# Cross-attention: low parts of the context on VectorE in halves, VectorE's batch list rearranged, value weights split in the first batch

## The chip, the cores and the metric

One core of one Trainium2 chip runs the whole program. The metric is the device time of one execution in microseconds (us), the median of several executions of the same program.

## The reference, cut to what matters

A decoder layer on x (16 batches, 224 tokens, 512 wide): self-attention, cross-attention to a context (16, 750, 512), then a quantised feed-forward. Only the cross-attention is touched:

```python
def _L0_xattn_ref(query, key, Wq, Wk, Wv):
    Q = jnp.einsum('bsd,ed->bse', query, Wq)
    K = jnp.einsum('bsd,ed->bse', key, Wk)
    V = jnp.einsum('bsd,ed->bse', key, Wv)
    alpha = jnp.einsum('bqd,bkd->bqk', Q, K)
    alpha = jax.nn.softmax(alpha, axis=2)
    return jnp.einsum('bqk,bkd->bqd', alpha, V)
...
x = x + _L0_xattn_ref(_layernorm(x, axis=-1), ctx_1024, L0_xattn_Wq, L0_xattn_Wk, L0_xattn_Wv)
```

## The kernel before

Three stages follow one another: self-attention, cross-attention (`cross_attention`, in the trace from about 660 to 1201 us), feed-forward. A barrier lies between them. The query and key weights are folded into one matrix ahead of the stage; the value weights are applied after the attention (`project_out`).

Each factor of a product is split in a high part, rounded to the type fp32r by ScalarE, and a low part, the difference. A product is three passes of matmuls (high x high, low x high, high x low; `product`, L1316). So each batch needs high and low parts of y transposed (`yt`), of the query (`qt`), of the context in both layouts (`ctx_t_hi`, `ctx_t_lo`: 128 partitions x 3000; `ctx_hi`, `ctx_lo`: 125 x 3072), of the probabilities transposed (`pt`) and of the attended context (`ut`). Most low parts are one VectorE subtraction of the high part from a PSUM bank. The two of the context are subtractions between two SBUF tensors, on POOL (L1054, L1059), and the first batch's `ctx_t_lo` is shared by POOL and VectorE (L1164).

Each engine runs its own list for a batch b, written out by hand, and semaphores join the lists:

- TensorE: scores(b), transposes of y(b+1), project_out(b-1), transposes of the probabilities (b), query of b+1, attend(b). attend(b) waits for all of pt_lo(b) (`pt_ready`) and for `ctx_ready`.
- ScalarE: ut high (b-1), context_high(b), exponentials of the first 112 tokens, y high (b+1), exponentials of the rest, context_t_high(b+1), pt high (b), query high (b+1).
- VectorE: ut low (b-1), maxima, layernorm statistics of b+2, maxima, y low, residual(b-1) as project_out finishes, reciprocal_sums(b) (its first instruction, L1234, adds two SBUF columns), layernorm(b+2), pt low (b), query low (b+1), and `ternary`, which quantises a piece of the feed-forward's weights.
- POOL: context_low(b), seven small instructions for the layernorm's reciprocal root, context_t_low(b+1).
- SP (all loads and stores): x_in(b+2), context_t(b+1) once the low part of b is done, x_res(b), a weight piece, the signs of the last piece, context(b+1), x2 store.

`body(-1)` and `body(0)` are a start-up. There the value weights are loaded ahead of the batches and split at the end of `body(-1)`: `value_w_hi` on ScalarE (L1144) and `value_w_lo` on VectorE (L1169), each in front of the engine's work for batch 0.

## Time and profile before

| | |
|---|---|
| device time, 3 runs | 1544.51, 1545.49, 1549.44 us; median 1545.49 |
| the profiled execution, first to last instruction | 1543.9 us |
| TensorE busy | 1412.4 us (91%) |
| VectorE busy | 1045.2 us (68%) |
| ScalarE busy | 785.3 us (51%) |
| POOL busy | 671.0 us (43%) |
| mean granted clock of TensorE | 0.972 of full speed |

The only time of the profiled execution itself is its span; the median of the runs lies 1.6 us above it. Busy shares are means over three stages with different limits, so they do not say what one stage waits for.

### The profile page before, as it was taken

The page shows a single profiled execution, that of the slowest core. Times are in us where ns is not written, and L with a number is a line of the kernel's source. Part 1 is how long each engine was busy: PE and PEld are TensorE (multiplying, and loading weights), DVE is VectorE, ACT ScalarE, POOL GpSimd, SP SyncE. Part 2 cuts the span into 40 slices and gives each one's busy share as a digit, 9 for nine tenths or more (in the row PEclk, how much of TensorE's full clock was granted, in tenths as well). Part 3 has the DMA queues.
Part 4 walks back from the last instruction along what each step waited for, and adds up shares of the span by engine and source line. Part 5 has one row for each costly group of instructions (what it writes and reads, how often), then busy time and mean ns, then how long its engine had stood idle before and what let it go on. Part 6 is the DMA issues. An engine that isn't in the chain of part 4 may idle for free. (4 is left out here: it accounts for less than half of the span.)

```text
span 1543.9 us, 29929 instructions
## 1 busy us (share of the span) xinstructions
PE 1412.4 (91%) x10322; PEld 1123.6 (73%) x10322; DVE 1045.2 (68%) x1986; ACT 785.3 (51%) x2035; POOL 671.0 (43%) x735
## 2 busy tenths in 40 slices
PE   5899999999999998858999999999999699999998
PEld 4788888888788886547989989899888255555553
DVE  5777777777777776336665556656664688898895
ACT  3555656665565566324333443333432476676764
POOL 3666666666666665225544555445542111111110
PEclk9999999999999999978999999999999899999999
DMA  6666666666666666275566555665552621211211
GB/s 200 158 158 157 156 149 155 155 155 156 155 155 155 155 150 163 85 203 140 173 190 205 158 156 179 194 193 153 166 171 64 221 74 61 76 67 61 82 61 42
DMA packets 110032, 220.32 MB, mean 143 GB/s; under 512 B 12496, under 2 KB 43712, under 8 KB 109984
## 3 DMA queue, kind: packets, MB, share of 16 engines
q1 hardware_dynamic: 109984, 219.70, 50.8%
q8 instruction: 28, 0.46, 0.1%
q14 instruction: 20, 0.16, 0.0%
HBM read 132.61 MB, written 28.31 MB: 104 GB/s over the span
## 5 line engine op out<-in xcount | busy, mean ns | idle before, releaser
L1059 POOL TENSOR_TENSOR ca_ctx_lo<-ca_ctx_raw,ca_ctx_hi 125x3072 fp32r<-125x3072 f32 x16 | 110.6, 6912 | 240.7 <-ACT ca_ctx_hi L1121 240.7
L349 ACT ACTIVATE sa_probs<-sa_scores,sa_neg_max 112x224 f32<-112x224 f32 x256 | 119.2, 466 | 161.5 <-DVE sa_neg_max L478 161.5
L282 POOL TENSOR_TENSOR sa_probs<-sa_probs,sa_rsums 112x896 f32<-112x896 f32 x64 | 114.3, 1787 | 96.1 <-DVE sa_rsums L483 96.1
L272 POOL TENSOR_TENSOR sa_swapped<-sa_swapped,sa_sin 128x448 f32<-128x448 f32 x64 | 75.6, 1182 | 153.2 <-DVE sa_swapped L466 153.1
L1316 PE MATMUL ca_bank<-ca_pt_hi,ca_ctx_hi 125*128 125x224 f32 x384 | 111.0, 289 | 30.3 <-DVE ca_pt_lo L1242 30.3
L487 DVE COPY sa_probs_t<-sa_turned 112x336 f32<-112x336 f32 x128 | 64.2, 502 | 104.3 <-PE sa_turned L668 104.3
L1594 ACT ACTIVATE ff_gate<-ff_gate_psum,ff_scale_gate 128x512 f32<-128x512 f32 x112 | 74.3, 688 | 102.4 <-PE ff_gate_psum L1791 94.9
L42 POOL TENSOR_TENSOR tile_tmp<-tile_mean_var,tile_newton 128x1 f32<-128x1 f32 x28 | 5.4, 192 | 271.0 <-DVE tile_mean_var L1638 260.5
L1791 PE MATMUL ff_gate_psum<-ff_gate_w,ff_y_t 128*128 128x512 bf16 x448 | 116.4, 383 | 4.4 <-DMA ff_up_w<-w_ternary 4.4
L1797 PE MATMUL ff_up_psum<-ff_up_w,ff_y_t 128*128 128x512 bf16 x448 | 115.9, 381 | 0.0
L1054 POOL TENSOR_TENSOR ca_ctx_t_lo<-ca_ctx_t_raw,ca_ctx_t_hi 128x3000 fp32r<-128x3000 f32 (+1 forms) x16 | 106.1, 6632 | 18.5 <-ACT ca_ctx_t_hi L1117 18.5
L1316 PE MATMUL ca_bank<-ca_pt_lo,ca_ctx_hi 125*128 125x224 f32 x384 | 109.1, 284 | 0.0
L1316 PE MATMUL ca_bank<-ca_pt_hi,ca_ctx_lo 125*128 125x224 f32 x384 | 108.7, 283 | 0.0
L1816 PE MATMUL ff_down_psum<-ff_down_w,ff_h_t 128*128 128x512 bf16 x448 | 104.0, 386 | 1.5 <-ACT ff_h_t L1603 1.5
L668 PE MATMUL sa_turned<-identity,sa_probs 112*112 112x112 f32 x768 | 96.6, 262 | 7.8 <-POOL sa_probs L283 4.5
L1316 PEld LDWEIGHTS ca_bank<-ca_pt_hi,ca_ctx_hi 125*128 125x128 f32 x384 | 77.4, 202 | 33.2 <-DVE ca_pt_lo L1242 33.2
L1676 DVE SCALAR_TENSOR_TENSOR ff_h<-ff_up_psum,ff_scale_up,ff_gate 128x512 f32<-128x512 f32 x112 | 83.6, 747 | 21.8 <-PE ff_up_psum L1797 14.1
L1089 ACT CAST ca_ut_hi<-ca_bank 128x448 fp32r<-128x448 f32 x32 | 17.1, 533 | 154.3 <-PE ca_bank L1316 154.3
L351 ACT ACTIVATE sa_probs<-sa_scores,sa_neg_max 112x112 f32<-112x112 f32 x256 | 95.2, 372 | 0.0
L668 PEld LDWEIGHTS sa_turned<-identity,sa_probs 112*112 112x112 f32 x768 | 80.5, 134 | 20.2 <-POOL sa_probs L283 4.9
L1316 PE MATMUL ca_bank<-ca_ctx_t_hi,ca_qt_hi 128*112 128x376 f32 (+1 forms) x256 | 85.3, 333 | 2.1 <-DVE ca_qt_lo L1217 2.1
L1316 PE MATMUL ca_bank<-ca_ctx_t_lo,ca_qt_hi 128*112 128x376 f32 (+1 forms) x256 | 85.6, 334 | 0.0
(181 smaller groups left out, 4467.4 us busy)
## 6 DMA issues: line engine op xcount, KB each, us to landing
sa_stacked<-sa_parts SPq DMA_DIRECT2D x512, 112.0 KB, 2.3
ca_ctx_t_raw<-in_context_t SPq DMA_DIRECT2D x16, 1500.0 KB, 14.4
ca_ctx_raw<-in_context SPq DMA_DIRECT2D x16, 1500.0 KB
sa_w_raw<-in_w_pieces SPq DMA_DIRECT2D x16, 768.0 KB, 5.2
ca_w_piece<-in_w_pieces SPq DMA_DIRECT2D x16, 768.0 KB, 10.2
x_in<-in_x SPq DMA_DIRECT2D x16, 448.0 KB, 3.9
sa_x_res<-in_x SPq DMA_DIRECT2D x16, 448.0 KB, 4.8
x<-sa_x_out SPq DMA_DIRECT2D x16, 448.0 KB, 5.8
```

The source lines that it names most:

```text
L272: nc.gpsimd.tensor_tensor(swapped[c % 2][:], swapped[c % 2][:], sin[:], ALU.mult).then_inc(rope_product, 1)
L282: nc.gpsimd.tensor_tensor(probs[gp][:, :, 0:2 * T], probs[gp][:, :, 0:2 * T], late, ALU.mult)
L349: nc.scalar.activation(probs[gp][:, h, 0:2 * T], scores[0:T, h, 0:2 * T], ACT.Exp, bias=neg_max[gp][:, G + h:G + h + 1], accum_out=sums[gp ...
L351: last = nc.scalar.activation(probs[gp][:, h, 2 * T:3 * T], scores[0:T, h, 2 * T:3 * T], ACT.Exp, bias=neg_max[gp][:, h:h + 1], accum_out= ...
L668: last = nc.tensor.transpose(turned[h % 2][0:T, n * T:(n + 1) * T], probs[gp][:, h, at:at + T], identity[0:T, 0:T])
L1054: nc.gpsimd.tensor_tensor(ctx_t_lo[:, chunks, :], ctx_t_raw[:, chunks, :], ctx_t_hi[:, chunks, :].bitcast(F32), ALU.subtract).then_inc(ctx ...
L1059: nc.gpsimd.tensor_tensor(ctx_lo[:], ctx_raw[:], ctx_hi[:].bitcast(F32), ALU.subtract).then_inc(ctx_ready, 1)
L1316: last = mm(out, left(i, c), right(j, c), start=(c == 0 and k == 0), stop=(c == chunks - 1 and k == 2))
L1676: nc.vector.scalar_tensor_tensor(h[p][:, c * 512:(c + 1) * 512], up_psum[c % 2][:], scale_up[p][:], gate[c % 2][:], ALU.mult, ALU.mult).th ...
L1791: last = mm(gate_psum[c % 2][:], y_t[p][:, k, :], gate_w[:, k, c * 512:(c + 1) * 512], start=(k == 0), stop=(k == KC - 1))
L1797: last = mm(up_psum[c % 2][:], y_t[p][:, k, :], up_w[:, k, c * 512:(c + 1) * 512], start=(k == 0), stop=(k == KC - 1))
L1816: last = mm(down_psum[:], h_t[:, k, :], down_w[:, k, :], start=(k == 0), stop=(k == FC - 1))
```

## The change

The low parts of the context leave POOL. VectorE computes them, each in two halves: two of `ctx_lo(b)` between the maxima, two of `ctx_t_lo(b+1)` around the residual and the statistics. ScalarE's high parts, SP's loads and their semaphores are cut in the same halves. In VectorE's list reciprocal_sums and layernorm move behind pt low. The value weights are loaded in `body(0)` behind the first weight piece and split at the end of batch 0. The one matmul for the weights' mean (`w_sum`) moves behind the first transposes of y. SP, ScalarE and VectorE, cut to the core:

```diff
         def _(sp):
-            load_context_t(sp, 0)
-            load_context(sp, 0)
-            sp.dma_start(value_w_raw[:], w_v_t.rearrange("(c p) n -> p c n", p=128)).then_inc(value_w_loaded, 16)
+            for n in range(2):
+                load_context_t(sp, 0, n)
+            for n in range(2):
+                load_context(sp, 0, n)
...
                 if ahead:
-                    if static and b == 0:
-                        sp.wait_ge(ctx_t_first, 1)
-                    sp.wait_ge(ctx_t_ready, b + 1)
-                    load_context_t(sp, b + 1)
+                    for n in range(2):
+                        sp.wait_ge(ctx_t_ready, 2 * b + n + 1)
+                        load_context_t(sp, b + 1, n)
...
+                if static and b == 0:
+                    sp.dma_start(value_w_raw[:], w_v_t.rearrange("(c p) n -> p c n", p=128)).then_inc(value_w_loaded, 16)
                 if ahead:
-                    sp.wait_ge(ctx_ready, b + 1)
-                    load_context(sp, b + 1)
+                    for n in range(2):
+                        sp.wait_ge(ctx_ready, 2 * b + n + 1)
+                        load_context(sp, b + 1, n)
...
             def context_t_high(b):
-                act.wait_ge(ctx_t_loaded, 16 * b + 16)
-                nc.scalar.copy(ctx_t_hi[:], ctx_t_raw[:]).then_inc(ctx_t_hi_ready, 1)
+                for n in range(2):
+                    act.wait_ge(ctx_t_loaded[n], 16 * b + 16)
+                    if not (isinstance(b, int) and b == 0):
+                        act.wait_ge(scores_psum, 2 * b)
+                    nc.scalar.copy(ctx_t_hi[:, t_half[n], :], ctx_t_raw[:, t_half[n], :]).then_inc(ctx_t_hi_ready, 1)
...
+            def context_t_low(b, n):
+                dve.wait_ge(ctx_t_hi_ready, 2 * b + n + 1)
+                nc.vector.tensor_tensor(ctx_t_lo[:, t_half[n], :], ctx_t_raw[:, t_half[n], :],
+                                        ctx_t_hi[:, t_half[n], :].bitcast(F32), ALU.subtract).then_inc(ctx_t_ready, 1)
...
                 if here:
+                    context_low(b, 0)
                     maxima(b, 0)
-                if ahead2:
-                    statistics(b + 2, p)
-                    dve.wait_ge(bn_step, 2 * b + 4)
-                if here:
+                    context_low(b, 1)
                     maxima(b, 1)
-                if ahead2:
-                    aggregate(p)
                 if ahead:
                     turn_y(b + 1)
+                if static and b == -1:
+                    weight_limits()
+                if ahead:
+                    context_t_low(b + 1, 0)
                 if before:
                     residual(b - 1, 1 - p)
-                if here:
-                    reciprocal_sums(b, p)
-                if static and b == -1:
-                    context_t_low()
-                if ahead2 and here:
-                    layernorm(b + 2, p)
+                if ahead2:
+                    statistics(b + 2, p)
+                    dve.wait_ge(bn_step, 2 * b + 4)
+                if ahead:
+                    context_t_low(b + 1, 1)
+                if ahead2:
+                    aggregate(p)
                 if here:
                     turn_probs(b)
                 if ahead:
-                    halves(qt_banks, qt, qt_ready, qt_hi_ready, 2 * b + 2)
+                    half_low(qt_banks, qt, qt_ready, qt_hi_ready, 2 * b + 2, 0)
+                if here:
+                    reciprocal_sums(b, p)
+                if ahead2 and here:
+                    layernorm(b + 2, p)
+                if ahead:
+                    half_low(qt_banks, qt, qt_ready, qt_hi_ready, 2 * b + 2, 1)
                 if static and b == -1:
                     layernorm(1, 1)
-                    value_low()
                 if here:
                     ternary(b, p)
+                if static and b == 0:
+                    value_low()
```

POOL loses `context_low` and `context_t_low` and keeps `reciprocal_std`. `context_low(b, n)`, `context_high` and the SP helpers are cut in the same way as the pair shown.

## Rows read from the trace of the kernel before

**Rows 1.** Busy time by engine (x instructions), granted clock, DMA share, GB/s; batches 1 to 14

```profile
719.96:1163.55 443.59, 419.65 (x2971) 397.39 (x2970) 267.84 (x428) 169.69 (x266) 215.25 (x119) 0.98 0.58 174
```

**Rows 2.** Waits of 719 to 1164 us: waiter, releaser, total us, times, longest

```profile
PE ca_bank L1316 <- DVE ca_pt_lo L1242: 23.9, 14, 1.8
```

**Rows 3.** Timeline of TensorE in batch 5: start us, us, idle before

```profile
848.32 0.34 PE L1316 MATMUL ca_bank<-ca_ctx_t_hi,ca_qt_hi 128*112 128x376 f32 x1
...
869.30 0.27 PE L1316 MATMUL ca_bank<-ca_yt_hi,folded_lo 128*128 128x224 f32 x1
869.40 0.27 PE L1316 MATMUL ca_bank<-ca_yt_lo,folded_hi 128*128 128x224 f32 x1
871.48 0.37 PE L1316 MATMUL ca_bank<-ca_pt_hi,ca_ctx_hi 125*128 125x224 f32 x1 [1.80 <-DVE ca_pt_lo L1242]
...
879.61 0.34 PE L1316 MATMUL ca_bank<-ca_ctx_t_hi,ca_qt_hi 128*112 128x376 f32 x1
```

**Rows 4.** Timeline of the other engines in batch 5

```profile
848.95 2.77 ACT L1121 CAST ca_ctx_hi<-ca_ctx_raw 125x3072 fp32r<-125x3072 f32 x1
...
856.80 1.00 DVE L1225 TENSOR_REDUCE ca_half_max<-ca_bank 112x1 f32<-112x376 f32 x2 [1.74 <-PE ca_bank L1316]
...
859.14 2.70 ACT L1117 CAST ca_ctx_t_hi<-ca_ctx_t_raw 128x3000 fp32r<-128x3000 f32 x1
...
861.91 6.75 POOL L1054 TENSOR_TENSOR ca_ctx_t_lo<-ca_ctx_t_raw,ca_ctx_t_hi 128x3000 fp32r<-128x3000 f32 x1 [0.89 <-ACT ca_ctx_t_hi L1117]
...
863.05 0.75 DVE L1255 SCALAR_TENSOR_TENSOR ca_x_out<-ca_bank,ca_rsum,ca_x_res 112x512 f32<-112x512 f32 x1 [1.92 <-PE ca_bank L1316]
863.47 1.41 ACT L1110 CAST ca_pt_hi<-ca_bank 125x448 fp32r<-125x448 f32 x3 [1.64 <-PE ca_bank L1358]
863.72 4.96 DVE L1234 TENSOR_TENSOR ca_total<-ca_sums 112x2 f32<-112x2 f32 x1
...
869.74 1.68 DVE L1242 TENSOR_TENSOR ca_pt_lo<-ca_bank,ca_pt_hi 125x448 fp32r<-125x448 f32 x3
```

**Rows 5.** VectorE's groups of 719 to 1164 us: busy us, mean ns, idle before

```profile
L1234 DVE TENSOR_TENSOR ca_total<-ca_sums 112x2 f32<-112x2 f32 x14 | 69.2, 4944 | 0.0
...
L1192 DVE BATCH_NORM_STATS2 bn<-x_in 112x6 f32<-112x512 f32 x26 | 16.7, 685 | 0.0
```

**Rows 6.** VectorE: the half of the start-up, and L1234 of the last batch

```profile
L1164 DVE TENSOR_TENSOR ca_ctx_t_lo<-ca_ctx_t_raw,ca_ctx_t_hi 128x1500 fp32r<-128x1500 f32 x1 | 1.7, 1722 | 4.9 <-ACT ca_ctx_t_hi L1117 4.9
...
1178.17 0.15 DVE L1234 TENSOR_TENSOR ca_total<-ca_sums 112x2 f32<-112x2 f32 x1
```

**Rows 7.** attend(4) and attend(14) on TensorE, and the stretch behind attend(4)

```profile
838.55 0.37 PE L1316 MATMUL ca_bank<-ca_pt_hi,ca_ctx_hi 125*128 125x224 f32 x1 [1.75 <-DVE ca_pt_lo L1242]
...
840.00:844.00 4.00, 4.00 (x24) 4.00 (x23) 2.74 (x5) 0.00 (x0) 0.00 (x0) 0.57 1.03 277
...
1155.40 0.37 PE L1316 MATMUL ca_bank<-ca_pt_hi,ca_ctx_hi 125*128 125x224 f32 x1 [0.82 <-DVE ca_pt_lo L1242]
```

**Rows 8.** Timeline of the start-up, all engines (SPq is SP's issue of DMAs)

```profile
661.43 8.57 SPq L982 DMA_DIRECT2D ca_value_w_raw<-in_w_v_t  x1
...
669.59 4.95 POOL L1054 TENSOR_TENSOR ca_ctx_t_lo<-ca_ctx_t_raw,ca_ctx_t_hi 128x1500 fp32r<-128x1500 f32 x1 [3.70 <-ACT ca_ctx_t_hi L1117]
...
674.63 0.40 PE L1316 MATMUL ca_bank<-ca_ctx_t_hi,ca_qt_hi 128*112 128x376 f32 x1 [2.08 <-DVE ca_qt_lo L1217]
...
687.55 1.90 ACT L1144 CAST ca_value_w_hi<-ca_value_w_raw 128x2048 fp32r<-128x2048 f32 x1 [14.43 <-DMA ca_value_w_raw<-in_w_v_t]
...
696.69 2.83 PE L1358 MATMUL ca_bank<-identity,ca_probs 112*125 112x112 f32 x12 [12.83 <-ACT ca_probs L1102]
...
701.22 7.31 DVE L1202 TENSOR_SCALAR y<-x_in,mean_var,rstd 112x512 f32<-112x512 f32 x2 [2.12 <-POOL rstd L1049]
...
710.18 0.39 PE L1316 MATMUL ca_bank<-ca_pt_hi,ca_ctx_hi 125*128 125x224 f32 x1 [4.93 <-DVE ca_pt_lo L1242]
```

**Rows 9.** DMA issues: KB each, median us from issue to landing

```profile
ca_ctx_t_raw<-in_context_t SPq DMA_DIRECT2D x16, 1500.0 KB, 14.4
```

More of the change, by code:

```diff
@@ L894, in cross_attention @@
         bank = [psum(f"bank{n}", [128, 512]) for n in range(8)]
+        t_half = [slice(0, KC // 2), slice(KC // 2, KC)]
+        half = [slice(0, NK // 2), slice(NK // 2, NK)]
         out_banks, yt_banks, pt_banks, qt_banks = (4, 5), (6, 7), (6, 7, 0), (1, 2)
-        w_sum = bank[1]
+        w_sum = bank[3]
         tile_loaded = sem("tile_loaded")
@@ L1114, in context_t_high @@
             def context_t_high(b):
-                act.wait_ge(ctx_t_loaded, 16 * b + 16)
-                nc.scalar.copy(ctx_t_hi[:], ctx_t_raw[:]).then_inc(ctx_t_hi_ready, 1)
-            def context_high(b):
-                act.wait_ge(ctx_loaded, 16 * b + 16)
-                nc.scalar.copy(ctx_hi[:], ctx_raw[:]).then_inc(ctx_hi_ready, 1)
+                for n in range(2):
[3 more added lines that the diff above has]
+                    nc.scalar.copy(ctx_t_hi[:, t_half[n], :], ctx_t_raw[:, t_half[n], :]).then_inc(ctx_t_hi_ready, 1)
+            def context_high(b):
+                for n in range(2):
+                    act.wait_ge(ctx_loaded[n], 16 * b + 16)
+                    if not (isinstance(b, int) and b == 0):
+                        act.wait_ge(ut_psum, 2 * b)
+                    nc.scalar.copy(ctx_hi[:, half[n], :], ctx_raw[:, half[n], :]).then_inc(ctx_hi_ready, 1)
             def body(b, parity=None):
@@ L1211, in turn_y, with half_low @@
                                             ALU.subtract).then_inc(yt_ready, 1)
[L1213 to L1220 removed]
+            def half_low(source, target, ready, hi_ready, count, n):
+                dve.wait_ge(hi_ready, count + n + 1)
+                nc.vector.tensor_tensor(target[1][:, 2 * n:2 * n + 2, :],
+                                        bank[source[n]][:, 0:2 * S].rearrange("p (c q) -> p c q", c=2),
+                                        target[0][:, 2 * n:2 * n + 2, :].bitcast(F32),
+                                        ALU.subtract).then_inc(ready, 1)
             def maxima(b, t):
@@ L1269, in body @@
                 if before:
-                    halves(out_banks, ut, ut_ready, ut_hi_ready, 2 * b - 2)
+                    for n in range(2):
+                        half_low(out_banks, ut, ut_ready, ut_hi_ready, 2 * b - 2, n)
                 if static and b == B:
@@ L1276, in body @@
                 if here:
+                    context_low(b, 0)
                     maxima(b, 0)
+                    context_low(b, 1)
+                    maxima(b, 1)
+                if ahead:
+                    turn_y(b + 1)
+                if static and b == -1:
+                    weight_limits()
+                if ahead:
+                    context_t_low(b + 1, 0)
+                if before:
+                    residual(b - 1, 1 - p)
                 if ahead2:
@@ L1280, in body @@
                     dve.wait_ge(bn_step, 2 * b + 4)
-                if here:
-                    maxima(b, 1)
+                if ahead:
+                    context_t_low(b + 1, 1)
                 if ahead2:
                     aggregate(p)
-                if ahead:
-                    turn_y(b + 1)
-                if before:
-                    residual(b - 1, 1 - p)
-                if here:
-                    reciprocal_sums(b, p)
-                if static and b == -1:
-                    context_t_low()
-                if ahead2 and here:
-                    layernorm(b + 2, p)
                 if here:
@@ L1383, in attend @@
                         last.then_inc(ut_psum, 1)
-            pe.wait_ge(ones_ready, 1)
-            mm(w_sum[:, 0:3], ones[:], w_total[:], start=True, stop=True).then_inc(w_sum_psum, 1)
-            pe.wait_ge(w_limit_step, 1)
             def body(b, parity=None):
@@ L1396, in body @@
                     turn_y(b + 1)
+                if static and b == -1:
+                    pe.wait_ge(ones_ready, 1)
+                    mm(w_sum[:, 0:3], ones[:], w_total[:], start=True, stop=True).then_inc(w_sum_psum, 1)
                 if before:
```

54 lines of the change are left out of this document (16 added, 38 removed).

## The prediction

> **What bounds the kernel now.** I read the busy time by stage first. In batches 1 to 14 TensorE is busy for 419.65 of 443.59 us [rows 1]: the stage is TensorE's, and what can be won there is the 23.9 us in which it idles. The view of waits gives all of these to one wait: 14 times, at most 1.8 us, attend waits for pt_lo [rows 2]. No wait of this stretch names ctx_lo or ctx_t_lo, so POOL's work is not waited for directly. The timeline of batch 5 says why pt_lo is late [rows 3, 4]. The third pt_hi is ready at 863.47 + 1.41 = 864.88, but VectorE begins pt_lo only at 869.74, because L1234, an addition of two columns, holds it from 863.72 to 868.68. That is to the hundredth until POOL's ctx_t_lo ends (861.91 + 6.75 = 868.66). L1234 takes 4944 ns on the mean of 14 batches [rows 5] and 0.15 us in the last one, where POOL has no such instruction left [rows 6]. So the stall comes from the encounter of the two engines, not from the addition. Two other places matter: the granted clock falls to half behind some of these gaps [rows 7], and in the start-up TensorE idles 12.83 and 4.93 us [rows 8].
>
> **Price of one batch's gap.** The last query matmul starts at 869.40 and attend at 871.48; the two query matmuls in front start 0.10 apart, so the gap is worth 2.08 - 0.10 = 1.98. Batch 5, from scores at 848.32 to scores at 879.61, takes 31.29 [rows 3]; without the gap 29.31.
>
> **The change in batches 1 to 14.** I count from the start of scores(b), 848.32 in batch 5. TensorE without a gap ends the query at 869.50, so it wants pt_lo at 21.2. The new VectorE list must deliver it by then.
> - A half subtraction: 1.72 us for 1500 elements, the row of the same shape on VectorE [rows 6]; 1536 elements by proportion 1.76. Four are 6.96 per batch. From below nothing beats this row. From above a half at POOL's pace is 6.75 / 2 = 3.4 [rows 4]. I take 1.72, the same engine and shape.
> - A half of ScalarE's high part: half of 2.70 and a little, 1.4 [rows 4]. The list of ScalarE keeps its order.
> - The two ctx_lo halves go into idle time: the second maxima start at 8.5 and had 1.74 us of idle in front of them [rows 4]. Half 0 waits for ScalarE's first half at 0.6 + 1.4 = 2.0 and ends at 3.8; half 1 follows the first maxima and is done at about 7.3. Cost nothing, as long as the maxima stay at 8.5. If that cover were gone, the exponentials and all below would move back by the overlap.
> - ctx_t_lo half 0: ScalarE starts at 10.8 (859.14), so 12.2 to 14.0. Residual: first half to 14.8, second when project_out ends at 14.7 (863.05) and so to 15.5 (0.75 each). Statistics 2 x 0.685, to 16.85 [rows 5]. ctx_t_lo half 1 to 18.6. Two aggregates at 0.15 each, priced as the small L1234 [rows 6], to 18.9. pt_lo, three in 1.68, to 20.6; pt_hi has been ready since 16.6.
> - That is 0.6 us before TensorE's 21.2. The gap goes; the margin is thin but counts only steps that have a row. The longer bound of 3.4 for both ctx_t_lo halves would give pt_lo at 23.9, a gap of 2.7 instead of 1.98.
> - What is late next: reciprocal_sums and layernorm now run behind pt_lo, query low and ternary behind them. pt_lo used to end at 23.1 (871.42 [rows 4]) and ends 2.5 earlier; what is put behind it is at most 1.7 (layernorm's two instructions priced as the residual's of the same width, 0.75 each, and L1234 unheld [rows 4, 6]). So the tail ends no later than now, while scores(b+1) come 2 us sooner; ternary, its end, feeds only a store, and if it ran over, the ut low parts behind it would have until project_out, 9 us on. POOL's reciprocal root starts at 18.9; its seven small instructions are hidden by the same tail.
> - SP: context_t(b+1) used to wait for POOL's 868.66; now its halves wait for VectorE at 14.0 and 18.6, against 20.3. So the loads start sooner, and a load lands 14.4 us after its issue [rows 9], and the next use is 29.3 + 12.2 - 18.6 = 23 us later. SP issues two DMAs more per batch, in time in which it now waits. Cover: DMA at a 0.58 share [rows 1], 0.63 in the shorter time.
>
> Sum: 13 batches at 1.98 = 25.7, and batch 14, whose wait is 0.82 against 1.80 [rows 3, 7], 1.0. The clock: attend(4) to attend(5) takes 32.93 [rows 3, 7] against the 31.29 of batch 5; behind attend(4) the mean granted clock is 0.57 over four microseconds, which is the lower of the two levels (1.2 of 2.4 GHz) for most of them. That is 1.6 us per case, and 443.59 - 12 x 31.29 - 32.9 - 30.3 (batch 14, 1.0 less than 31.3) = 4.9 more in the other batches, so four such cases, 6.5 us. TensorE had idled 1.75 us before that fall; with no gap I expect none. Check: 443.59 - 14 x 29.31 = 33.3, and 25.7 + 1.0 + 6.5 = 33.2. I take **33**. Bounds: 26.7 if the four falls stay, 34 if attend, whose first matmuls start slowly behind a gap, is smoother too.
>
> **The start-up.**
> - scores(0) at 674.63 waited in truth for POOL's piece of ctx_t_lo (669.59 + 4.95 = 674.54) [rows 8], which took longer than half of 6.75. The query itself ended at 674.63 - 2.08 = 672.55, and its last high and low part need some 1.2 us (a third of 1.41 and of 1.68 [rows 4], and two semaphores): 673.8. w_sum's move lets all of it start sooner; no row here prices that, between 0 and 1.2. I take 0.9: 672.9. Gain 1.8 (0.8 to 2.0).
> - turn_probs(0) at 696.69 waits for exponentials, which wait for maxima and for ScalarE; both engines sit in front of the value weights, landed at 687.55 [rows 8]. Now nothing of batch 0 waits for them. In batch 5 the second exponentials are done when ScalarE goes on to ctx_t at 859.14, 10.8 after scores [rows 3, 4]; so here at 672.9 + 11.0 = 683.9. It was 22.06 after scores. Gain 11.0. Bounds: 8 if context 0 comes 3 us behind need, 11.2 by batch 5's pace.
> - attend(0) at 710.18, 13.5 after turn_probs(0). VectorE was held by POOL in layernorm (7.31 for two subtractions) [rows 8]. Now the chain is ScalarE's halves of ctx_t(1) 683.8 to 686.6, VectorE's half, statistics, half, aggregates, pt_lo: 685.3 + 1.72 + 1.37 + 1.72 + 0.3 + 1.68 = 692.1, that is 8.2 after. Gain 5.3. This needs context_t(1) by 684; the start-up's loads in front of it (3 MB of context 0, 0.45 of x) are what the value weights' 1 MB used to follow, and those landed at 687.5. As a bound I let it land then: 0.7 us lost; at worst 6 us late, 6 us lost.
> - attend(0) to scores(1): 9.8 (710.18 to 719.96 [rows 1, 8]) against 8.1 in batch 5 (871.48 to 879.61). The 1.7 is the clock behind a 4.93 us gap. A gap of 1.5 to 2 remains, so I count half, 0.8.
> - The value weights' split moves to the end of batch 0, 1.9 on ScalarE [rows 8] and, by 2048 elements at the pace of 1.72 for 1500, 2.35 on VectorE; the cover is attend(0), 8.1 us, and scores(1), as its user is project_out(0) behind them. Without that cover it would cost these 4.3.
>
> Together 18.9, of which I take **18** for loads that come a little late. Sum 33 + 18 = 51; span 1543.9 - 51 = 1492.9; the median lies 1.6 above the span: **1494.5**. Nothing is changed in the other stages; the last batch's own gap before attend, chained through ScalarE and VectorE, stays.
>
> **Rivals.**
> 1. *Part of the gap stays.* pt_lo comes up to 1 us later than 20.6 (semaphores between ScalarE and VectorE, a half of 2 us). For: 0.6 of margin in a chain of nine steps. Against: each step has a row. At 0.5 us per batch, 7 us, and two to four falls of the clock, 3 to 6: 1505.
> 2. *context_t(1) late and start-up half won.* 6 lost: 1500.5.
> 3. *The move wins nothing in the steady batches*: VectorE's work takes the place of its stall. VectorE loses 4.8 us of stall and gains 6.96 of work, and all four halves stand before pt_lo. For: this arithmetic. Against: VectorE idles in the list ahead of the maxima and the residual, 1.74 and 1.92 us in these rows alone [rows 4], and without the 69.2 held it is busy 199 of 443.59 us [rows 1, 5]. Gap as before, start-up won: 1527. The Trainium skill, Perfetto Trace Analysis, Optimizing Scalar/DVE Operations, says that because GpSimd and VectorE share a read port, offloading between those two might not help. By that rule the time would be this rival's 1527, by the rows 1494.5; the trace bears the shared resource out (4.94 us of L1234 beside POOL, 0.15 without), but after the change POOL has nothing long left to meet.
> 4. *Slower*: the 6.96 - 4.8 = 2.2 us more work in the list falls wholly ahead of pt_lo. Then pt_lo ends at 23.1 + 2.2 = 25.3, the gap is 4.1, 2.2 more than now in 14 batches, 30 us, less 18: 1557. It decides from a gap of 1.98 + 18 / 14 = 3.3, pt_lo at 24.4, 3.8 later than my sum. No row shows such a step.
> 5. *Nothing changes*: stall and gap have another cause. The match of 868.68 and 868.66 and the last batch speak against it: 1545.
>
> **How the numbers follow.** Forecast (1488 to 1500) 0.69; rival 1 (1500 to 1512) 0.14; rival 2 0.05; rival 3 0.05; rival 4 0.04; rival 5 0.02; better than 1488 0.01. A range from 1488 to 1508 takes the forecast, rival 2 and most of rival 1: about 0.84; the lower end is the sum with the upper bounds of both parts, 34 and, with a clock that stays up at attend(0), 20 (1491.5), and the spread of the runs shown below it. Faster or slower than 0.3% (4.6 us) is about what a measurement tells from no change: faster 0.94, same 0.02, slower 0.04.
>
> **What would show it.** L1234 at 0.15 to 0.2 us in every batch; the group of VectorE's halves near 1.72 and 1.76; attend's wait for pt_lo gone from the waits or below 0.3 each; scores to scores at 29.3 in all batches, without a stretch of low clock; POOL with only small instructions. In the start-up: turn_probs(0) some 11 us after scores(0), and ScalarE not waiting for the value weights. I would be wrong if pt_lo still comes behind the query's last matmul, which the timeline would show as an idle mark at attend, or if VectorE waits for a loaded half of the context, or if the halves take more than 2 us.

## The result and the profile after

The changed kernel takes 1499.65 us (median of 4 runs, 1498.11 to 1501.35), the kernel before 1547.01 in runs beside it (4 runs, 1544.51 to 1549.44): a ratio of 0.9692, 95% interval 0.9676 to 0.9708. The forecast was 1494.5 with a range of 1488 to 1508. The profiled execution has a span of 1499.3 us, 44.6 less than before. Its busy times over the whole program:

```profile
span 1499.3 us, 30151 instructions
...
PE 1402.9 (94%) x10322; PEld 1117.1 (75%) x10322; DVE 1076.0 (72%) x2049; ACT 787.2 (53%) x2067; POOL 454.3 (30%) x703
```

First the steady batches. The row that answers to [rows 1], from scores(1) to scores(15), with the same columns:

```profile
710.22:1120.05 409.83, 409.83 (x2971) 390.04 (x2970) 296.66 (x484) 172.00 (x294) 24.26 (x91) 1.00 0.63 191
```

TensorE is busy for all of the 409.83 us, where it was busy for 419.65 of 443.59, and its granted clock is 1.00. POOL falls from 215.25 to 24.26 us, VectorE rises from 267.84 to 296.66. The list of waits of this stretch has no row in which TensorE waits for pt_lo; before there were 14 [rows 2]. Batch 2 on TensorE, to be held against [rows 3]; there is no idle mark at attend:

```profile
760.61 0.28 PE L1320 MATMUL ca_bank<-ca_yt_lo,folded_hi 128*128 128x224 f32 x1
760.73 0.28 PE L1320 MATMUL ca_bank<-ca_pt_hi,ca_ctx_hi 125*128 125x224 f32 x1
...
768.76 0.34 PE L1320 MATMUL ca_bank<-ca_ctx_t_hi,ca_qt_hi 128*112 128x376 f32 x1
```

VectorE in the same batch, the chain that delivers pt_lo (against [rows 4]):

```profile
751.78 1.72 DVE L1157 TENSOR_TENSOR ca_ctx_t_lo<-ca_ctx_t_raw,ca_ctx_t_hi 128x1500 fp32r<-128x1500 f32 x1 [1.52 <-ACT ca_ctx_t_hi L1108]
...
756.24 1.72 DVE L1157 TENSOR_TENSOR ca_ctx_t_lo<-ca_ctx_t_raw,ca_ctx_t_hi 128x1500 fp32r<-128x1500 f32 x1
...
758.03 1.65 DVE L1239 TENSOR_TENSOR ca_pt_lo<-ca_bank,ca_pt_hi 125x448 fp32r<-125x448 f32 x3
...
760.13 0.15 DVE L1231 TENSOR_TENSOR ca_total<-ca_sums 112x2 f32<-112x2 f32 x1
```

scores(2) starts at 739.49, so pt_lo ends 20.19 us later (759.68) and attend starts 21.24 later. The forecast had 20.6 and 21.2. The groups of VectorE over the whole stage (against [rows 5, 6]): the halves cost what the forecast priced, and the small addition, now L1231, is never held.

```profile
L1162 DVE TENSOR_TENSOR ca_ctx_lo<-ca_ctx_raw,ca_ctx_hi 125x1536 fp32r<-125x1536 f32 x32 | 56.2, 1757 | 20.4 <-ACT ca_ctx_hi L1115 20.4
L1157 DVE TENSOR_TENSOR ca_ctx_t_lo<-ca_ctx_t_raw,ca_ctx_t_hi 128x1500 fp32r<-128x1500 f32 x32 | 55.1, 1721 | 26.2 <-ACT ca_ctx_t_hi L1108 25.7
...
L1231 DVE TENSOR_TENSOR ca_total<-ca_sums 112x2 f32<-112x2 f32 x16 | 2.4, 148 | 0.0
```

Now the start-up, on SP, TensorE and ScalarE (against [rows 8]):

```profile
664.35 0.92 SPq L977 DMA_DIRECT2D ca_ctx_t_raw<-in_context_t  x2
...
676.19 0.43 PE L1320 MATMUL ca_bank<-ca_ctx_t_hi,ca_qt_hi 128*112 128x376 f32 x1 [1.35 <-DVE ca_qt_lo L1214]
...
676.94 1.48 ACT L1115 CAST ca_ctx_hi<-ca_ctx_raw 125x1536 fp32r<-125x1536 f32 x1 [1.54 <-DMA ca_ctx_raw<-in_context]
...
686.84 1.47 ACT L1115 CAST ca_ctx_hi<-ca_ctx_raw 125x1536 fp32r<-125x1536 f32 x1 [8.41 <-DMA ca_ctx_raw<-in_context]
...
692.60 2.83 PE L1360 MATMUL ca_bank<-identity,ca_probs 112*125 112x112 f32 x12 [7.11 <-ACT ca_probs L1091]
...
702.18 0.28 PE L1320 MATMUL ca_bank<-ca_pt_hi,ca_ctx_hi 125*128 125x224 f32 x1
```

The value weights hold up nothing any more, but ScalarE waits 8.41 us for the second half of context 0, and the exponentials are queued behind it (686.84 is when its copy starts, 22.5 us after the stage). TensorE still idles 7.11 us, where it idled 12.83. Stage by stage (starts of the phases on TensorE; the stage starts with SP's first load, 660.49 before and 664.35 after):

| | before | after | difference | forecast |
|---|---|---|---|---|
| self-attention, not changed | 660.49 | 664.35 | +3.9 | 0 |
| stage start to scores(0) | 14.14 | 11.84 | -2.3 | -1.8 |
| scores(0) to turn_probs(0) | 22.06 | 16.41 | -5.65 | -11.0 |
| turn_probs(0) to attend(0) | 13.49 | 9.58 | -3.9 | -5.3 |
| attend(0) to scores(1) | 9.76 | 8.04 | -1.7 | -0.8 |
| scores(1) to scores(15) | 443.60 | 409.83 | -33.8 | -33 |
| rest | | | -1.1 | 0 |

The start-up gave 13.6 us where 18 was forecast.

### The profile page after: what moved, and what is told of

Its sections match the earlier page's. It is cut to its first block and busy times, and to the rows that moved or that the text cites. A ratio compares the mean times of both kernels' runs of the same rounds, so it can differ in the third digit from the quotient of the medians.

```text
span 1499.3 us, 30151 instructions
## 1 busy us (share of the span) xinstructions
PE 1402.9 (94%) x10322; PEld 1117.1 (75%) x10322; DVE 1076.0 (72%) x2049; ACT 787.2 (53%) x2067; POOL 454.3 (30%) x703
## 5 line engine op out<-in xcount | busy, mean ns | idle before, releaser
L42 POOL TENSOR_TENSOR rs_tmp<-mean_var,newton 112x2 f32<-112x2 f32 x32 | 6.2, 195 | 388.3 <-DVE mean_var L1194 383.0
L1320 PE MATMUL ca_bank<-ca_pt_hi,ca_ctx_hi 125*128 125x224 f32 x384 | 106.2, 277 | 1.5 <-DVE ca_pt_lo L1239 1.5
L1320 PE MATMUL ca_bank<-ca_pt_lo,ca_ctx_hi 125*128 125x224 f32 x384 | 105.2, 274 | 0.0
L1320 PE MATMUL ca_bank<-ca_pt_hi,ca_ctx_lo 125*128 125x224 f32 x384 | 104.9, 273 | 0.0
L1320 PE MATMUL ca_bank<-ca_ctx_t_hi,ca_qt_lo 128*112 128x376 f32 (+1 forms) x256 | 85.6, 334 | 0.0
L1817 PEld LDWEIGHTS ff_down_psum<-ff_down_w,ff_h_t 128*128 128x128 bf16 x448 | 44.0, 99 | 55.6 <-issue 8.6
L1798 PEld LDWEIGHTS ff_up_psum<-ff_up_w,ff_y_t 128*128 128x128 bf16 x448 | 44.2, 99 | 53.8 <-issue 1.6
```

Source lines behind the costliest of these rows:

```text
L1320: last = mm(out, left(i, c), right(j, c), start=(c == 0 and k == 0), stop=(c == chunks - 1 and k == 2))
L1798: last = mm(up_psum[c % 2][:], y_t[p][:, k, :], up_w[:, k, c * 512:(c + 1) * 512], start=(k == 0), stop=(k == KC - 1))
L1817: last = mm(down_psum[:], h_t[:, k, :], down_w[:, k, :], start=(k == 0), stop=(k == FC - 1))
```

## The experiments

Theory A: the gap in front of attend is decided by what stands ahead of pt_lo in VectorE's list. Rival: it is decided by POOL's long subtractions meeting VectorE, and so by the move. Ratios are against the kernel before, timed on the same chip in the same session (1546.33 us beside the first four kernels, 1548.81 beside e5 to e8, 1547.05 beside e9 to e11, 1547.20 beside e12).

**e1, the order alone.** In the kernel before, reciprocal_sums and layernorm go behind pt low, and POOL keeps both low parts whole:

```diff
-                if here:
-                    reciprocal_sums(b, p)
                 if static and b == -1:
                     context_t_low()
-                if ahead2 and here:
-                    layernorm(b + 2, p)
                 if here:
                     turn_probs(b)
+                if here:
+                    reciprocal_sums(b, p)
+                if ahead2 and here:
+                    layernorm(b + 2, p)
```

> The kernel before with one edit: reciprocal_sums and layernorm stand behind pt low in VectorE's list; the context's low parts stay whole and on POOL. Theory A (the stall is an instruction of VectorE that meets POOL's long one, and it only costs because it stands in front of pt low): L1234 still takes about 5 us or as long as POOL's instruction lasts beyond it, but behind pt low; attend waits less than 0.3 us per batch, scores to scores 29.3 us, attend(0) about 5 us sooner; 33.8 from the steady batches and about 6 from the start-up: about 1507 us (1502 to 1513). Theory B (the low parts must leave POOL for the gain): the gap of 1.8 us stays in most batches, 1535 us or more.

Measured: 1506.47 us (1504.39 to 1507.36), ratio 0.9735 [0.9719, 0.9751]. scores(1) to scores(15) takes 409.8 us, the same as in the changed kernel, with no wait for pt_lo. One batch, VectorE and POOL:

```profile
876.82 1.69 DVE L1242 TENSOR_TENSOR ca_pt_lo<-ca_bank,ca_pt_hi 125x448 fp32r<-125x448 f32 x3 [0.24 <-ACT ca_pt_hi L1110]
878.42 2.99 DVE L1234 TENSOR_TENSOR ca_total<-ca_sums 112x2 f32<-112x2 f32 x1
```
```profile
874.65 6.74 POOL L1054 TENSOR_TENSOR ca_ctx_t_lo<-ca_ctx_t_raw,ca_ctx_t_hi 128x3000 fp32r<-128x3000 f32 x1 [0.92 <-ACT ca_ctx_t_hi L1117]
```

The two engines still meet: L1234 is held until POOL ends (874.65 + 6.74 = 881.39, and 878.42 + 2.99 = 881.41). But now it stands behind pt_lo, and nobody waits for it. pt_lo itself runs beside POOL's instruction and is not held: 1.69 us here, 1.68 in [rows 4], where POOL was done. It subtracts from a PSUM bank, L1234 adds two SBUF columns. The whole steady gain comes without moving any work off POOL.

**e2, the value weights alone.** In the kernel before, only their load and split move to batch 0:

```diff
-            sp.dma_start(value_w_raw[:], w_v_t.rearrange("(c p) n -> p c n", p=128)).then_inc(value_w_loaded, 16)
...
+                if static and b == 0:
+                    sp.dma_start(value_w_raw[:], w_v_t.rearrange("(c p) n -> p c n", p=128)).then_inc(value_w_loaded, 16)
                 if ahead:
                     sp.wait_ge(ctx_ready, b + 1)
...
-                if static and b == -1:
+                if static and b == 0:
                     act.wait_ge(value_w_loaded, 16)
...
                     layernorm(1, 1)
-                    value_low()
                 if here:
                     ternary(b, p)
+                if static and b == 0:
+                    value_low()
```

> The kernel before with one edit: the value weights are loaded behind the first weight piece and split at the end of batch 0. Theory A (they only cost in the start-up): turn_probs(0) comes 5 to 6 us sooner, as in the changed kernel; VectorE is still held by POOL ahead of attend(0); the steady batches stay at 31.3 and 32.9 us: 1539 to 1543 us. Rival (what stands in front is the load of context 0, not the value weights): within 2 us of the kernel before.

Measured: 1539.46 us (1537.61 to 1540.78), ratio 0.995 [0.9933, 0.9966], 6.9 less than before. turn_probs(0) starts 12.6 us after scores(0) instead of 22.06. That is 9.5 us sooner, where 5 to 6 were expected; 2.8 of it are lost again up to scores(1), as TensorE now waits 6.36 us for pt_lo at attend(0). So the time came out as expected, but not by the steps expected. The batches keep their 31.3 us, with 32.9 in four.

**e3, both of these, POOL keeping the low parts.** The edits of e1 and e2 together.

> The kernel before with both edits, order and value weights; the low parts whole and on POOL. Theory A: about 1501 us (1497 to 1506), so that the move to VectorE itself is worth no more than 0 to 5 us. Theory B: about 1530 us or more.

Measured: 1496.06 us (1494.92 to 1497.35), ratio 0.9674 [0.9658, 0.969], 0.9 us under the lower end of the range expected. The period is 29.27 us. In one batch even layernorm (VectorE's L1203) is held for most of POOL's instruction, and again nobody waits:

```profile
806.63 1.69 DVE L1243 TENSOR_TENSOR ca_pt_lo<-ca_bank,ca_pt_hi 125x448 fp32r<-125x448 f32 x3 [0.37 <-ACT ca_pt_hi L1111]
...
808.66 7.31 DVE L1203 TENSOR_SCALAR y<-x_in,mean_var,rstd 112x512 f32<-112x512 f32 x2
```
```profile
808.48 6.75 POOL L1055 TENSOR_TENSOR ca_ctx_t_lo<-ca_ctx_t_raw,ca_ctx_t_hi 128x3000 fp32r<-128x3000 f32 x1
```

**e4, the changed kernel with the old order.** reciprocal_sums and layernorm go back in front of pt low; the low parts stay on VectorE:

```diff
+                if here:
+                    reciprocal_sums(b, p)
+                if ahead2 and here:
+                    layernorm(b + 2, p)
                 if here:
                     turn_probs(b)
...
-                if here:
-                    reciprocal_sums(b, p)
-                if ahead2 and here:
-                    layernorm(b + 2, p)
```

> The changed kernel with reciprocal_sums and layernorm back in front of pt low. Theory A (the order is what counts): layernorm waits for POOL's seven small instructions, which start behind the aggregates, so pt low ends near 24 us after the start of scores instead of 20.2; TensorE wants it at 21.2, so a gap of about 2.8 us per batch returns and low stretches of the clock with it: 1540 to 1550 us. Theory B (only the move off POOL counts): L1234 takes 0.15 us, no gap over 0.7 us, 1500 to 1511 us.

Measured: 1553.30 us (1552.14 to 1555.99), ratio 1.0041 [1.0027, 1.0055]: slower than before, though POOL's long instructions are gone. The waits of 714 to 1150 us (total, times, longest), then VectorE, POOL and TensorE in one batch:

```profile
PE ca_bank L1320 <- DVE ca_pt_lo L1239: 31.9, 13, 2.5
DVE y L1200 <- POOL rstd L1053: 30.2, 13, 2.4
```
```profile
797.69 0.13 DVE L1231 TENSOR_TENSOR ca_total<-ca_sums 112x2 f32<-112x2 f32 x1
797.85 0.17 DVE L1234 RECIPROCAL ca_rsum<-ca_total 112x2 f32<-112x2 f32 x1
800.32 1.00 DVE L1200 TENSOR_SCALAR y<-x_in,mean_var,rstd 112x512 f32<-112x512 f32 x2 [2.29 <-POOL rstd L1053]
801.24 1.68 DVE L1239 TENSOR_TENSOR ca_pt_lo<-ca_bank,ca_pt_hi 125x448 fp32r<-125x448 f32 x3
```
```profile
799.99 0.20 POOL L1053 TENSOR_TENSOR rstd<-rs_tmp 112x2 f32<-112x2 f32 x1
```
```profile
802.97 0.37 PE L1320 MATMUL ca_bank<-ca_pt_hi,ca_ctx_hi 125*128 125x224 f32 x1 [2.43 <-DVE ca_pt_lo L1239]
```

L1231 is free (0.13 us), but layernorm now waits 2.29 us for POOL's reciprocal root, because the statistics come later than before, and pt_lo stands behind it. The stall of the two engines has become a wait: without it, 2.43 - 2.29 = 0.14 us of the gap would be left. Nine of the 14 periods take 33.6 us and four 31.9; the granted clock of the stretch is 0.97, with a gap of 2.3 to 2.5 us in 13 batches. With nine falls of the clock the time lies above the 1540 to 1550 expected.

e4 is not the old list as a whole. The statistics stay in their new place, behind the residual, and that makes POOL's root late. The move with the statistics in their old place, between the maxima, was not run. So e4 shows that reciprocal_sums and layernorm must not stand ahead of pt low in this list; what the move alone would win is not shown.

With e10 and e11 (below), the changed kernel and e3 once more on one chip, this makes a table of medians. All four have the late value weights; the right column has the low parts on VectorE in halves, with the loads cut to match and the weights' mean moved:

| | low parts on POOL | on VectorE |
|---|---|---|
| reciprocal_sums and layernorm ahead of pt low | 1539.46 (e2) | 1553.30 (e4, statistics late) |
| behind pt low | 1498.35 (e11) | 1500.65 (e10) |

**e5, the margin.** The changed kernel with a VectorE reduction over 1500 columns per batch (1716 ns) ahead of the second half of ctx_t_lo; its result is not used:

```diff
+                if ahead and here:
+                    dve.wait_ge(ctx_t_ready, 2 * b + 2)
+                    dve.wait_ge(ctx_t_hi_ready, 2 * b + 4)
+                    nc.vector.tensor_reduce(scratch[:], ctx_t_raw[:, t_half[1], :], AX_X, ALU.max)
                 if ahead:
                     context_t_low(b + 1, 1)
```

> The changed kernel with one more VectorE instruction per batch, a maximum over 1500 columns (about 1.6 us, its result unused), in front of the second half of ctx_t_lo. Theory A (VectorE's list in front of pt low is a chain with about 1.0 us of margin in the changed kernel): pt low ends near 21.8 us after the start of scores, TensorE wants it at 21.2, so a gap of 0.5 to 0.7 us per batch returns: 7 to 10 us over 14 batches, up to 6 more if the clock falls again: 1507 to 1516 us. Rival (VectorE has room, as it idles 28% of the time): within 2 us of the changed kernel's 1499.65.

Measured: 1509.84 us (1504.65 to 1510.53), ratio 0.9743 [0.9719, 0.9767]. The period is 30.0 us, 0.73 more than 29.27, so 1.72 - 0.73 = 0.99 us of the addition was slack; the timeline gave 21.24 - 20.19 = 1.05. The wait is back (708 to 1130 us):

```profile
PE ca_bank L1325 <- DVE ca_pt_lo L1240: 6.6, 13, 0.9
```

**e6, the loads behind context 0 held back.** The changed kernel; SP waits until context 0 has landed before it issues x_in and context_t(1):

```diff
                     if not (static and b == 0):
                         sp.wait_ge(y_ready, 2 * b)
+                    else:
+                        sp.wait_ge(ctx_loaded[1], 16)
```

> The changed kernel with one more wait on SP in batch 0: the loads behind context 0 (x of batch 2, context_t of batch 1, residual, weight piece, value weights) are issued only when context 0 has landed. Theory C (these loads share the DMA engines with context 0, and its second half lands late for that): it lands about 14.5 us after the stage's start instead of 22.5, turn_probs(0) comes about 23 us after the stage's start instead of 28.2; some of it is given back because context_t(1) lands later: 1494 to 1498 us. Rival (the halves or their issue make it late): the landing stays at 22 us and the time within 2 us of 1499.65.

Measured: 1499.89 us (1496.43 to 1501.67), ratio 0.9688 [0.9665, 0.9711]. The second half of context 0 comes 18.25 us after the stage starts (680.37 - 662.12) instead of 22.5, and turn_probs(0) 12.1 us after scores(0) instead of 16.4. So the loads behind context 0 make it 4.2 us late, about half of the 8.41 that ScalarE waited. The landing at 14.5 us was missed: the other half of the wait stays. The time was missed too, as context 1 is now late: batch 0 is 3.9 us shorter than in the changed kernel (30.11 against 34.03), batch 1 2.9 longer (32.20 against 29.27). ScalarE, then TensorE at attend(1):

```profile
680.37 1.48 ACT L1117 CAST ca_ctx_hi<-ca_ctx_raw 125x1536 fp32r<-125x1536 f32 x1 [4.44 <-DMA ca_ctx_raw<-in_context]
...
713.44 1.48 ACT L1117 CAST ca_ctx_hi<-ca_ctx_raw 125x1536 fp32r<-125x1536 f32 x1 [7.18 <-DMA ca_ctx_raw<-in_context]
```
```profile
728.21 0.37 PE L1322 MATMUL ca_bank<-ca_pt_hi,ca_ctx_hi 125*128 125x224 f32 x1 [2.10 <-DVE ca_pt_lo L1241]
```

**e7, the exponentials ahead of the late load.** e3, with context_high of batch 0 behind the exponentials on ScalarE and the statistics behind the second maxima on VectorE:

```diff
                 if here:
-                    context_high(b)
+                    if not (static and b == 0):
+                        context_high(b)
                     exponentials(b, p, 0)
...
+                if static and b == 0:
+                    context_high(b)
```

> The kernel of order and value weights (low parts on POOL), in batch 0 with context_high behind the exponentials on ScalarE and the statistics behind the second maxima on VectorE. Theory C (the exponentials of batch 0 only wait because they are queued behind context 0's landing): turn_probs(0) about 24 us after the stage's start instead of 26.9, attend(0) about 3 us sooner unless POOL's low part of context 0 is then the last to come: 1492 to 1495 us. Rival (another wait takes its place at attend(0)): 1495 to 1498 us.

Measured: 1499.75 us (1498.46 to 1501.09), ratio 0.969 [0.9674, 0.9706], no faster than e3 (0.9674). turn_probs(0) comes 11.1 us after scores(0), but attend(0) then waits for POOL's ctx_lo(0), which needs the high part that was put back (690.52 + 6.85 = 697.37; attend(0) at 697.51). The wait has moved by one step. A second one follows: layernorm is held 7.41 us beside POOL's ctx_t_lo(1) (699.69 to 707.10; POOL's ends at 706.36), query low stands behind it, and scores(1) waits 2.44 us for that. Here the hold costs time behind pt_lo as well. Both ranges expected, 1492 to 1495 and 1495 to 1498, were missed.

**e8, a reduction in place of the addition of two columns.** The kernel before; the sum of the same two columns as an instruction with one input:

```diff
-                nc.vector.tensor_tensor(total[:], sums[p][:, :, 0:1], sums[p][:, :, 1:2],
-                                        ALU.add).then_inc(total_ready, 1)
+                nc.vector.tensor_reduce(total[:, :, 0], sums[p][:], AX_X, ALU.add).then_inc(total_ready, 1)
```

> The kernel before with L1234's addition of two SBUF columns written as a sum over one SBUF input. Theory A' (VectorE is held beside POOL's long instruction only in instructions of certain kinds, such as the addition of two SBUF inputs and layernorm's subtraction): L1234 falls from 4.9 to about 0.2 us, but layernorm right behind it is held in its place until POOL's instruction ends, 4.5 to 5 us in its first half; pt low is as late as before: 1544 to 1549 us. Rival (any VectorE instruction on SBUF data is held): L1234 stays at 4.9 us, same time.

Measured: 1533.36 us (1533.15 to 1533.56, 2 runs), ratio 0.9904 [0.9884, 0.9924]. The row of the stretch, the sum's group, layernorm and attend in one batch:

```profile
721.73:1152.11 430.38, 412.73 (x2970) 390.66 (x2969) 257.98 (x428) 169.61 (x266) 214.65 (x119) 1.00 0.59 178
```
```profile
L1234 DVE TENSOR_REDUCE ca_total<-ca_sums 112x2 f32<-112x4 f32 x14 | 2.0, 146 | 0.0
```
```profile
860.87 5.42 DVE L1202 TENSOR_SCALAR y<-x_in,mean_var,rstd 112x512 f32<-112x512 f32 x2
```
```profile
867.94 0.37 PE L1315 MATMUL ca_bank<-ca_pt_hi,ca_ctx_hi 125*128 125x224 f32 x1 [1.40 <-DVE ca_pt_lo L1241]
```

The sum is no longer held (146 ns), and the next instruction in the list, layernorm, is held in its place, as expected. The time was not: the gap falls from 1.80 to 1.40 us, the period from 31.3 to 30.85, and the four batches of 32.9 are gone. 13 x 0.44 = 5.7, 4 x 1.6 = 6.4 and batch 14, whose gap of 0.82 is gone (30.36 to 29.24), 1.1, make the 13.2 that the stretch lost (443.60 - 430.38). A gap shorter by 0.4 us in 13 batches was worth twice that, because the falls of the clock went with it.

**e9 to e11, a mixed version, and the two others again on one chip.** e10 is the changed kernel and e11 is e3 once more. e9 is e3 with the weights' mean behind the first transposes and the first context_t low part whole on VectorE:

```diff
-                nc.vector.tensor_tensor(ctx_t_lo[:, 2:KC, :], ctx_t_raw[:, 2:KC, :], ctx_t_hi[:, 2:KC, :].bitcast(F32),
-                                        ALU.subtract).then_inc(ctx_t_first, 1)
+                nc.vector.tensor_tensor(ctx_t_lo[:], ctx_t_raw[:], ctx_t_hi[:].bitcast(F32),
+                                        ALU.subtract).then_inc(ctx_t_ready, 1)
```

> The changed kernel once more, beside the two below on one chip. Theory A (the new order and the late value weights carry the whole gain; the move off POOL itself loses a little in the start-up, where the context's halves land late): 1499.5 us, 3 to 4 us above the kernel without the move. Rival (the two differ only by the chip and the execution): within 1.5 us of it.

> The kernel before with the new order and the late value weights, POOL keeping the low parts, once more. Theory A: 1496 us, 3 to 4 us under the changed kernel. Rival: within 1.5 us of it.

> The kernel before with the new order, the late value weights, the weights' mean behind the first transposes of y, and the first batch's whole context_t low part on VectorE (2 x 1.72 = 3.44 us) instead of half of it on POOL (4.95 us). Theory A: scores(0) starts 12.4 us after the stage instead of 14.2 (ScalarE's high part and 3.44 of VectorE behind it), the rest as in the kernel without the move: 1494.5 us, the fastest of the three. Rival (scores(0) waits for the query or the loads, not for the low part): 1496, the same as the kernel without the move.

Measured: e10 1500.65 us (1498.98 to 1501.96), ratio 0.9697 [0.9682, 0.9712]; e11 1498.35 (1494.27 to 1500.32), 0.9681 [0.9664, 0.9699]; e9 1502.78 (1492.95 to 1504.85), 0.9695 [0.9671, 0.972]. The intervals overlap: the kernel without the move is 2.3 us under the changed one, which the medians don't tell from nothing. The traces show a difference in the start-up: from the first load to scores(1) the kernel without the move takes 41.6 and 42.3 us (e3, e11), the changed one 45.9 and 46.2 (its first trace, e10). e9 missed what was expected, and its runs spread over 12 us, which no trace here explains. Its whole low part stands ahead of the query's low part in VectorE's list, and scores(0) waits for that, 14.2 us after the stage's first load at 663.72, as in e3 (VectorE, then TensorE):

```profile
673.00 3.28 DVE L1162 TENSOR_TENSOR ca_ctx_t_lo<-ca_ctx_t_raw,ca_ctx_t_hi 128x3000 fp32r<-128x3000 f32 x1 [6.55 <-ACT ca_ctx_t_hi L1115]
...
676.67 1.16 DVE L1215 TENSOR_TENSOR ca_qt_lo<-ca_bank,ca_qt_hi 128x448 fp32r<-128x448 f32 x2
```
```profile
677.88 0.66 PE L1314 MATMUL ca_bank<-ca_ctx_t_hi,ca_qt_hi 128*112 128x376 f32 x1 [3.68 <-DVE ca_qt_lo L1215]
```

**e12, why context 0 is late.** In e6 it landed at 18.25 us although nothing was queued behind it. While it loads alone, the DMA engines are busy for a third of their time; for context_t ahead of it they were busy for 0.93. Two windows of the kernel before, in [rows 8]'s stretch, context_t and then context 0, and one of e6, context 0 alone (columns as in [rows 1]: the last two are DMA share and GB/s):

```profile
662.50:664.50 2.00, 0.90 (x5) 0.55 (x3) 1.94 (x6) 1.06 (x2) 0.87 (x2) 0.50 0.93 351
666.50:669.00 2.50, 2.50 (x14) 2.50 (x13) 0.00 (x0) 2.19 (x1) 0.00 (x0) 0.50 0.33 128
```
```profile
668.50:679.00 10.50, 9.06 (x63) 8.87 (x63) 8.68 (x13) 4.00 (x4) 1.86 (x7) 0.98 0.33 129
```

context_t has 128 partitions, context 125. The share is the same 0.33 with one DMA for all of context 0 (before) and with two behind each other (e6), so it is not a matter of how many loads are queued. The Trainium skill (DMA: Bandwidth & Descriptors, Why a DMA increments its semaphore by 16 and not by 1) says that a transfer is spread over the largest number of engines, at most 16, that divides the slowest dimension of both its sides. By that page an estimate is 16 engines for 128 rows or 112, 13 for 13, and 5 for 125, a share of 5/16 = 0.31. The 0.33 at 128 GB/s agrees.

To see whether the rate makes context 0 late, the changed kernel was run with each half of context 0 loaded in two pieces, all else as it is:

```diff
             rows = ctx_rows[bass.ds(b * SK, SK), :].rearrange("(c p) d -> p c d", p=KT)
-            sp.dma_start(ctx_raw[:, half[n], :], rows[:, half[n], :]).then_inc(ctx_loaded[n], 16)
+            parts = [slice(0, 112), slice(112, KT)] if isinstance(b, int) and b == 0 else [slice(0, KT)]
+            for part in parts:
+                sp.dma_start(ctx_raw[part, half[n], :], rows[part, half[n], :]).then_inc(ctx_loaded[n], 16)
...
-                    act.wait_ge(ctx_loaded[n], 16 * b + 16)
+                    act.wait_ge(ctx_loaded[n], 16 * b + 32)
```

> The changed kernel with each half of context 0 (125 partitions) loaded by two DMAs, of 112 and of 13 partitions; all later batches as they are. While context 0's load ran alone, the DMA engines were busy for 0.33 of their time at 126 to 132 GB/s, against 0.9 and 400 GB/s for context_t's load of 128 partitions ahead of it. Theory A (a load of 125 partitions is served by about a third of the 16 engines, and that, not the loads queued behind it, makes context 0 late): the second half lands some 9 to 12 us after the stage starts instead of 22.5, ScalarE doesn't wait for it, turn_probs(0) comes 11 to 12 us after scores(0) instead of 16.4, TensorE's gap ahead of it shrinks from 7 to 2 or 3 us; 1492 to 1495 us, unless context_t(1), now next in the queue, is late. Rival (the rate is set by something that 112 partitions share, and the loads queued behind decide): the half lands at 18 to 22 us, 1498 to 1500 us.

Measured: 1492.63 us (1491.12 to 1493.15), ratio 0.9645 [0.9631, 0.9658], below the changed kernel's interval and the lowest of all versions run (its interval touches e3's). First a window of the changed kernel, in which context 0 loads; then the window of e12 in which it does; then ScalarE and TensorE of e12. A packet counts whole in the window in which it starts, so a share can read a little over 1.

```profile
670.00:673.00 3.00, 3.00 (x24) 3.00 (x23) 2.74 (x3) 2.15 (x3) 0.00 (x0) 0.79 0.35 134
```
```profile
668.00:672.00 4.00, 4.00 (x29) 4.00 (x29) 2.87 (x3) 2.91 (x3) 0.00 (x0) 0.74 1.06 305
```
```profile
677.03 1.48 ACT L1117 CAST ca_ctx_hi<-ca_ctx_raw 125x1536 fp32r<-125x1536 f32 x1 [1.54 <-DMA ca_ctx_raw<-in_context]
```
```profile
686.22 2.01 PE L1362 MATMUL ca_bank<-identity,ca_probs 112*125 112x112 f32 x12 [1.88 <-ACT ca_probs L1093]
...
694.59 0.27 PE L1322 MATMUL ca_bank<-ca_pt_hi,ca_ctx_hi 125*128 125x224 f32 x1
```

The second half's copy starts 13.96 us after the stage (677.03 - 663.07), later than the 9 to 12 expected, and ScalarE still waits 1.54 us for it. scores(0) is at 675.06, so turn_probs(0) comes 11.16 us later, the forecast's 11.0 once the load is nearly in time. attend(0) comes 8.37 after that. e12 and e3's way with POOL were not combined.

## Why the prediction was right, and where it was not

**The price of the gap and the sum of the batches** (33 forecast, 33.8 measured). The period is 29.27 against 29.31, no fall of the clock is left, and the chain on VectorE ends within 0.4 us of the forecast. The margin, 0.6 in the forecast, is 1.0 by timeline and by e5.

**What removes the gap.** The forecast read the stall rightly as the meeting of the two engines (868.68 and 868.66), and e1, e3 and e8 show the same match. But it weighed the move off POOL and the new order as one thing. They are not: the order alone gives all of the steady gain (e1), and the move adds nothing to it (scores(1) to scores(15) in 409.86 us in e10, 409.84 in e11). With reciprocal_sums and layernorm ahead of pt low the moved version is 13.8 us slower than the one that keeps POOL's work (e4 against e2), but that is the wait for POOL's root, which the late statistics bring; the move alone was not run. The forecast's list was right since it had the order in it.

**Rival 3, the move wins nothing in the batches.** Its time, 1527, is refuted. The forecast held it against a change that also reordered the list; behind the new order the move itself won nothing (1500.65 us in e10, 1498.35 in e11). The Trainium skill (Perfetto Trace Analysis, Optimizing Scalar/DVE Operations) says that offloading operations between GpSimd (POOL) and VectorE might not help. e10 beside e11 agrees. Rivals 1, 4 and 5 did not come. Of rival 2 the time came near (1500.5 for 1499.65 measured), but by chance: the late load is context 0, not context_t(1), and 3.9 us of the difference are of self-attention.

**The mis-sized term: turn_probs(0).** The forecast said that nothing of batch 0 waits any more and gave 11.0 us, with a bound of 8 "if context 0 comes 3 us behind need". It gained 5.65. The value weights had hidden a second late load: context 0's second half came 8.41 us after ScalarE was ready for it. The late load is not made by the halves or the move: with context 0 loaded whole ScalarE waits for it as well, 7.44 us in e2 and 8.01 in e3. e6 puts 4.2 us of it down to the loads behind, and e12 shows that the rate decides: with it repaired the phase takes 11.16, a gain of 10.9, though the loads behind are queued as before. In the start-up the prediction's own sign of being wrong is there: VectorE waits 6.52 us for a half of the context (L1162, at 688.34). The start-up rows of before have no landing time of context 0, since ScalarE was then held by the value weights; but the DMA share of 0.33 stood in the trace and was not read.

**turn_probs(0) to attend(0)** (5.3 forecast, 3.9 measured). The forecast let VectorE's chain decide, pt_lo done after 8.2 us. In the changed kernel it is done after 7.6 (698.56 + 1.65 - 692.60), but TensorE, without a gap, gets to attend(0) only after 9.58: behind the 7.11 us gap its granted clock is 0.69 in this phase, and back at 1.00 in the next; before, it was 0.87 and 0.83. So 1.4 us was lost here and 0.9 more than forecast won behind attend(0). In e12 a gap of 1.88 us is left, the granted clock is 0.80, and the phase takes 8.37; in e3, at 1.00, 6.74. That 8.37 is close to the forecast's 8.2 is chance, as pt_lo is done after 7.6 there too. The changed kernel's pt_lo in batch 0, and the two phases:

```profile
698.56 1.65 DVE L1239 TENSOR_TENSOR ca_pt_lo<-ca_bank,ca_pt_hi 125x448 fp32r<-125x448 f32 x3
```
```profile
692.60:702.18 9.58, 9.58 (x60) 9.58 (x61) 8.16 (x14) 4.36 (x6) 1.86 (x7) 0.69 0.36 137
702.18:710.22 8.04, 8.04 (x75) 8.04 (x73) 6.53 (x9) 2.87 (x3) 0.00 (x0) 1.00 1.02 235
```

**scores(0)** (1.8 forecast, 2.3 measured) is above its upper bound of 2.0 by 0.3, for an edit that no row priced. What share of it the move of the weights' mean has is open; e9 has that move, and its scores(0) comes at 14.2.

**The 6.4 us between the forecast span (1492.9) and the measured one** are 4.4 of the start-up and 3.9 of self-attention, which the change doesn't touch, less 0.8 in the batches and 1.1 in the rest. The profiled execution, 1501.35 us, is the slowest of the four; the median lies 5.2 above the forecast. The stage of cross-attention starts between 660.49 and 664.35 us in the profiled executions of these kernels; why is open.

## What to carry to other kernels

When a short instruction is held by another engine, ask first what is queued behind it: putting the critical instruction ahead of the held one won all of the steady gain here, with 6.75 + 6.9 = 13.7 us of work per batch left on the other engine. Then look at what stands behind the held one, as e7's scores(1) waited for that. When a change removes the wait that ends last, look for the landing time of every other load that the same instructions need, and read the DMA share while each runs alone (0.33 for context 0, in the trace of the kernel before). A load that runs alone at a third of the DMA engines can be worth cutting differently: here 125 rows into 112 and 13, 1492.63 us (ratio 0.9645) against 1499.65 (0.9692).

## What the runs showed of the hardware

- A load of 125 partitions ran at a DMA share of 0.33 and 128 GB/s, one of 128 partitions at 0.93 and 351; cut into 112 and 13, and with other loads beside it, the share was 1.06 at 305 GB/s. All later batches still load the context uncut. ScalarE waits for it in two of batches 1 to 14 (6.4 us in all), and TensorE for nothing that follows from it.
- VectorE's addition of two SBUF tensors is held while POOL subtracts (4.94 us mean before, 2.99 in e1's batch, 0.15 unheld); a reduction with one input is not (0.146 in e8), nor is a subtraction from PSUM (pt_lo, 1.69 beside POOL in e1); layernorm's pair of instructions, one tensor with two scalar columns, is (5.42 in e8 and 7.31 in e3 for the pair, 1.00 unheld). In the start-up of the kernel before, VectorE's half of ctx_t_lo began at 669.54, 0.05 us ahead of POOL's, and was not held (1.72, [rows 6]); there POOL's took 4.95 [rows 8] where half of 6.75 is 3.4.
- A small gap can cost more than its length. Behind gaps of about 1.8 us the clock fell in four of 13 batches (before, e2), behind 2.3 to 2.5 us in nine of 13 (e4), behind 1.3 to 1.4 and 0.5 to 0.9 us in none (e8, e5). A batch with a fall took 1.6 us longer (32.9 against 31.3, before).
